# Plain gathers with VectorE adds, and projections by block of rows, at the start of the attention stage

**Profiler page.** One profiled execution on the slowest core, in us unless ns is written; L12 is line 12 of the kernel. 1 busy time (PEld: TensorE's weight loads), 2 busy tenths in 40 slices (PEclk: granted clock), 3 DMA queues, 4 the chain that ended last, 5 costly groups with the idle time before them and its releaser, 6 DMA issues. The chain is left out here.

```text
span 3096.3 us, 40580 instructions
## 1 busy us (share of the span) xinstructions
PE 2819.5 (91%) x14290; PEld 2195.3 (71%) x14290; DVE 1586.1 (51%) x2962; ACT 1179.0 (38%) x2353; POOL 715.0 (23%) x687
## 2 busy tenths in 40 slices
PE   6889988899799889999999999379999999999798
PEld 3655646556577689999999999257777777777554
DVE  5555656556544244444444444046666656666432
ACT  3323223232222144444444444045555555555311
POOL 0422314224143321111111111344133133111000
PEclk8989989899799999999999999689999999999899
DMA  9000000000200065655556564566355255230000
GB/s 348 31 1 1 1 0 0 0 1 1 85 14 14 18 221 187 207 190 196 200 178 200 189 203 165 150 155 150 109 136 151 69 149 139 96 109 28 28 27 27
DMA packets 182608, 322.95 MB, mean 104 GB/s; under 512 B 33248, under 2 KB 83168, under 8 KB 182208
## 3 DMA queue, kind: packets, MB, share of 16 engines
q1 hardware_dynamic: 136912, 228.89, 22.2%
q0 software_dynamic: 27136, 58.84, 8.3%
q10 hardware_dynamic: 18432, 33.56, 2.8%
HBM read 258.23 MB, written 80.25 MB: 109 GB/s over the span
## 5 line engine op out<-in xcount | busy, mean ns | idle before, releaser
L1277 PE MATMUL e_ps<-e_w_hi,e_x_hi 128*128 128x352 f32 x1024 | 354.5, 346 | 0.0
L1279 PE MATMUL e_ps<-e_w_hi,e_x_lo 128*128 128x352 f32 x1024 | 332.6, 325 | 0.0
L1278 PE MATMUL e_ps<-e_w_lo,e_x_hi 128*128 128x352 f32 x1024 | 330.6, 323 | 0.0
L1608 ACT ACTIVATE t_pr<-t_ps,t_nb,t_rs 128x128 f32<-128x128 f32 (+3 forms) x256 | 156.8, 616 | 262.6 <-DVE t_nb L1718 262.5
L1147 ACT ACTIVATE e_x_hi<-e_ps 128x512 fp32r<-128x512 f32 x128 | 76.4, 597 | 321.6 <-PE e_ps L1270 321.6
L1278 PEld LDWEIGHTS e_ps<-e_w_lo,e_x_hi 128*128 128x128 f32 x1024 | 193.7, 189 | 0.0
L1277 PEld LDWEIGHTS e_ps<-e_w_hi,e_x_hi 128*128 128x128 f32 x1024 | 193.6, 189 | 0.0
L1279 PEld LDWEIGHTS e_ps<-e_w_hi,e_x_lo 128*128 128x128 f32 x1024 | 192.1, 188 | 0.0
L1852 PE MATMUL t_ps<-t_w_hi,t_x_hi 128*128 128x512 f32 (+1 forms) x512 | 181.4, 354 | 6.9 <-ACT t_qr L1573 5.3
L1912 PE MATMUL t_ps<-t_kT,t_qT 128*128 128x512 f32 (+3 forms) x512 | 177.3, 445 | 2.8 <-issue 2.8
L501 PE MATMUL a_ps<-a_xnT,a_w_in 128*128 128x512 f32 x384 | 175.1, 620 | 0.0
(11 more groups left out here) (300 smaller groups left out, 6630.0 us busy)
## 6 DMA issues: line engine op xcount, KB each, us to landing
expert_rows<-e_yo ACTq DMA_DIRECT2D x128, 256.0 KB, 3.9
t_w_hi<-att_hi SPq DMA_DIRECT2D x32, 1024.0 KB, 5.4
t_w_lo<-att_lo SPq DMA_DIRECT2D x32, 1024.0 KB, 7.8
e_raw_g<-in_w_gate SPq DMA_DIRECT2D x32, 704.0 KB, 4.4
e_raw_u<-in_w_up SPq DMA_DIRECT2D x32, 704.0 KB, 4.3
e_raw_d<-in_w_down SPq DMA_DIRECT2D x32, 512.0 KB, 4.0
e_a_raw<-in_w_att SPq DMA_DIRECT2D x16, 640.0 KB, 9.2
att_hi<-e_a_hi SPq DMA_DIRECT2D x16, 640.0 KB, 6.6
```

What stands on the lines that cost most here:

```text
L1277: eng.matmul(out, hi, w_hi[w][:, q, k, :], start=(k == 0), stop=False)
L1278: eng.matmul(out, hi, w_lo[w][:, q, k, :], start=False, stop=False)
L1279: mm = eng.matmul(out, lo, w_hi[w][:, q, k, :], start=False, stop=(k == ks - 1))
L1608: ins = eng.activation(pr[:, (g * NU + u) % PRS, k * w:(k + 1) * w], ps[:, (g * NU + u) % 2, k * w:(k + 1) * w], ACT.Exp, bias=nb[:, c:c + 1],
```

**Starting point.**

| what | value |
| --- | --- |
| time, median of 3 | 3092.76 us (3089.21 to 3092.86) |
| the profiled execution: its time, its span | 3098.13 us, 3096.3 us |
| TensorE busy | 2819.5 us (91%) |
| VectorE busy | 1586.1 us (51%) |
| ScalarE busy | 1179.0 us (38%) |
| GpSimd busy | 715.0 us (23%) |
| mean granted clock of TensorE | 0.947 of full speed |

**Computes.**

```python
# mixture of experts: every token adds TOP_K = 6 rows of the experts' output
y_tok = ye[flat_idx, safe_pos] * vmask
y = jnp.sum(y_tok.reshape(T, TOP_K, D) * topk_w[..., None], axis=1)
...
x = x + _L0_ffn_ref(_layernorm(x), ...)
x = x + _L1_attn_ref(_layernorm(x), ...)
# attention: 16 query heads, 4 key/value heads, head size 128, causal
q = (x @ Wq.T).reshape(b, t, N_HEADS, HEAD_DIM).transpose(0, 2, 1, 3)
k = (x @ Wk.T).reshape(b, t, N_KV_HEADS, HEAD_DIM).transpose(0, 2, 1, 3)
v = (x @ Wv.T).reshape(b, t, N_KV_HEADS, HEAD_DIM).transpose(0, 2, 1, 3)
q = _qknorm(q, q_scale)
k = _qknorm(k, k_scale)
...
attn = jax.nn.softmax(scores, axis=-1)
out = jnp.einsum('bhts,bhsd->bhtd', attn, v)
```

**Modification.** For sequence 0 the six rows of a token are fetched by plain gathers, all six of a tile together, into buffers that are not yet used at that time (`pr`, `pT_hi`, `pT_lo`; room for two tiles), and VectorE adds them to `xs`. The fetches of tiles 2 and 3 wait until tiles 0 and 1 have been added. `START` now goes by tile: turn the rows, project keys and values, project queries, with the turn of a tile's queries one tile later. ScalarE, VectorE and TensorE follow that order. Sequences 1 to 3 keep the adding gathers.

```diff
-        START = [(TURN_X, t) for t in range(TPS)] + [(TAKE_KV, t) for t in range(TPS)] +\
-                [j for s in range(2, NU) for j in PLAN.get(s, [])]
+        START = [(TURN_X, 0), (TAKE_KV, 0), (TAKE_Q, 0),
+                 (TURN_X, 1), (TAKE_KV, 1), (TAKE_Q, 1), (TURN_Q, 0),
+                 (TURN_X, 2), (TAKE_KV, 2), (TAKE_Q, 2), (TURN_Q, 1),
+                 (TURN_X, 3), (TAKE_KV, 3), (TAKE_Q, 3), (TURN_Q, 2), (TURN_K, 0), (TURN_Q, 3)]
...
+        rows_in = [pr[:, :, :]] + [t[:, :, :, :].bitcast(F32).rearrange("p j h n -> p j (h n)") for t in (pT_hi, pT_lo)]
+
+        def row_in(t, k):
+            j = t % 2 * TOP_K + k
+            return rows_in[j // TPS][:, j % TPS, :]
...
             def add_row(b, t, k):
-                after(eng, y_added[t], (b * TOP_K + k) * 16)
+                after(eng, y_added[t], ((b - 1) * TOP_K + k) * 16)
...
+            def fetch(t):
+                after(eng, y_taken, t - 1)
+                for k in range(TOP_K):
+                    eng.indirect_dma_start(row_in(t, k), None, dr["ye"],
+                                           bass.IndirectOffsetOnAxis(ap=gsp[:, t, k:k + 1], axis=0)).then_inc(y_ld[t % 2], 16)
...
-            for k in range(TOP_K):
-                for t in range(TPS):
-                    add_row(0, t, k)
+            fetch(0)
+            fetch(1)
             for t in range(TPS):
                 root_x(0, t, t + 1, t + 1, chain)
+                if t + 2 < TPS:
+                    fetch(t + 2)
...
+            def add_rows(t, chain):
+                eng.wait_ge(y_ld[t % 2], (t // 2 + 1) * (16 * TOP_K))
+                for k in range(TOP_K):
+                    ins = eng.tensor_tensor(xs[:, t, :], xs[:, t, :], row_in(t, k), ALU.add)
+                    if k < TOP_K - 1:
+                        chain.done(ins)
+                ins.then_inc(y_taken, 1)
+                eng.wait_ge(y_taken, t + 1)
...
             for t in range(TPS):
+                add_rows(t, chain)
                 stats(0, t, chain)
                 if t > 0:
-                    normal(0, t - 1)
-                if t > 1:
-                    rows_low(0, t - 2)
-            normal(0, TPS - 1)
-            for t in range(TPS - 2, TPS):
+                    v_low(0, 0, t - 1)
+                normal(0, t)
+                if t > 0:
+                    sums_q(0, t - 1)
                 rows_low(0, t)
-            for t in range(TPS):
-                v_low(0, 0, t)
+            v_low(0, 0, TPS - 1)
             scale_k(0, 0)
-            for t in range(TPS):
-                sums_q(0, t)
+            sums_q(0, TPS - 1)
```

More of the change, by code:

```diff
@@ L1421, in attention @@
         y_added = [sem(f"y_added{t}") for t in range(TPS)]
+        y_ld, y_taken = [sem(f"y_ld{t}") for t in range(2)], sem("y_taken")
         ln_var, ln_sd, xn_ready, x_lo_ready = sem("ln_var"), sem("ln_sd"), sem("xn_ready"), sem("x_lo_ready")
@@ L1650, in _ @@
             eng.wait_ge(c_ld, 16)
-            for t in range(TPS):
-                rows_high(0, t)
-            for t in range(TPS):
-                copy_kv(0, 0, t)
-            for what, t in START[2 * TPS:]:
-                if what == TAKE_Q:
+            for what, t in START:
+                if what == TURN_X:
+                    rows_high(0, t)
+                elif what == TAKE_KV:
+                    copy_kv(0, 0, t)
+                elif what == TAKE_Q:
                     copy_q(0, 0, t)
@@ L1668, in _ @@
         def _(eng):
+            def add_rows(t, chain):
[6 more added lines that the diff above has]
+                eng.wait_ge(y_taken, t + 1)
             def stats(b, t, chain):
-                eng.wait_ge(y_added[t], (b + 1) * (16 * TOP_K))
+                if not isinstance(b, int) or b > 0:
+                    eng.wait_ge(y_added[t], b * (16 * TOP_K))
                 chain.done(eng.bn_stats(st6[:, t, :], xs[:, b * TPS + t, :]))
@@ L1981, in _ @@
             eng.wait_ge(prep, 2)
[L1982 to L1987, removed]
+            for what, t in START:
+                if what == TURN_X:
+                    turn_rows(0, t)
+                elif what == TAKE_KV:
+                    project_kv(0, 0, t)
+                elif what == TAKE_Q:
                     project_q(0, 0, t)
```

**Outcome.** The edit saved 0.75% of the run time.

The changed kernel takes 3067.35 us (median of 4, 3066.29 to 3069.53) against 3090.99 us of the kernel before, run beside it (median of 4). The ratio is 0.9925, with a 95% interval of 0.9908 to 0.9942: 18 to 28 us faster. The profiled execution took 3066.29 us, its span is 3064.5 us.

What follows compares the result with a forecast made beforehand. TensorE idles behind 24 adding gathers with DMA full at 265 GB/s, then a serial tail. Last rows near 2009 + 21 tail + 3 clock and joins = first bias 2033, 26 us earlier; predicted 3068 us, range 3056 to 3083.

Steps and rivals of the forecast that it cites:

- Plain rows cost half of adding rows: DMA engines during the gathers: a plain row costs about 0.08 us against 0.158, so some 15 us of all engines, not 30.
- GpSimd's share: GpSimd issuing the 24 gathers: 0.96 us per plain gather against 1.57 adding, with 0.3 of issue about 30 us against 48.
- The last rows at about 2009 us: End of the first sequence's gathers: last tile in at about 2009 us, between 2004 and 2020.
- the third and fourth fetch: Gathers of the later tiles: they wait for adds of VectorE, which costs some us.
- The tail of 21 us behind the last rows: From the last rows to the first softmax bias: about 21 us of serial work in place of 37.5.
- The terms named for it: Last tile's tail: adds 4.1, statistics to halves 6.1, projections 5.3 (8 at half clock), Q copy and turn 2.3, scores 2.
- The 37.5 us: Kernel before: serial time from the last rows (2021.9) to the first bias of the softmax (2059.4).
- The 3 us more for a cold clock and joins: Before the first bias: 3 us added to 2009 + 21 for a cold clock and joins, giving 2033.
- The rest only shifts: Attention after the first bias: bound by TensorE, so it should only shift.
- The feared loss of clock over the whole attention stage: TensorE over 1100 us of attention: granted clock falling 0.025 after a shorter pause would cost 28 us, ending at 3100.

**Why the prediction was right.**

**The main cause.** The attention stage began with some 54 us in which TensorE had nothing to do, followed by a serial chain of turns and projections for four tiles. The change makes the time from the stage's start to the first softmax bias 61.2 us instead of 87.5, 26.3 us less, against 23.6 us in the medians of the two kernels run side by side. Two halves make it up: the last tile's statistics come 9.6 us sooner (46.5 instead of 56.1 us) and the tail behind them is 16.7 us shorter (14.7 instead of 31.4). Neither edit does this alone. With the plain gathers and the old order of projections the kernel took 3079.15 us, 12.6 less than the kernel before in its 13 runs beside it (3091.72; on that base both edits together are worth 24.4); with the adding gathers and the new order it took 3091.0 us, the same as before. Inside the stage they are worth 11.1 and -3.4 us, together 7.7 of the 26.3. The other 18.6 us exist only when tiles arrive one after another and the order of projections makes use of it. The change as a whole brings that arrival: it fetches a tile's six rows together where the kernel before went round robin. Adding gathers that go tile by tile, with the new order behind them, were not run, so how much of the 18.6 us that arrival would give without plain gathers is not shown.

**Plain rows cost half of adding rows: held.** The prediction took 0.158 us for an adding packet and about 0.08 for a plain row, so 30 against 15 us of all 16 engines. The trace shows 34.1 and 16.8 us, and the rate during the gathers rose from 265 to 388 GB/s. The price of a plain row was taken from the packets of the weights; in the trace a plain packet takes as long as an adding one (0.172 and 0.176 us) but carries two rows. That the adding itself is the reason was shown by dropping the addition from the first sequence's 24 gathers and keeping all waits: the kernel took 3077.96 us, 13.8 less. That run changed the time in the DMA engines and GpSimd's instruction together, so it does not part the two. The Trainium skill, page "DMA: Bandwidth & Descriptors", section "Where 436 GB/s comes from", puts the ceiling of the ports at about 435 GB/s and says that between HBM and SBUF a core's share of HBM, about 358 GB/s, binds. The 388 GB/s here stay under the first and lie above the second.

**GpSimd's share: held.** A plain gather takes it 0.95 us, as forecast from the gathers of the expert stage (0.96), against 1.56 for an adding one.

**The last rows at about 2009 us: held within its range, 2.5 us late.** The forecast, 2009 us on the time of the trace before, is 37.1 us after the stage's start; they landed at 39.6 us. The prediction expected the third and fourth fetch to lose some time behind VectorE's adds: GpSimd waited 3.12 us for the first tile's statistics before it could go on, and with one add of six in place of all the last rows were in 1.9 us sooner. The DMA engines stayed at 370 GB/s or more until about 2007 us, as the weights filled the gaps; the last weights came at 2006.9 us, and behind them only the last gathers ran, at a falling rate.

**The tail of 21 us behind the last rows: held, as a sum.** The terms named for it add up to 19.8 us with the projections at the full clock and 22.5 us at half of it. From the first add of the last tile (2012.47) to the first bias (2031.48) it is 19.0 us, at the full clock: adds 4.3, from the statistics to both halves 5.1, projections 4.3, the rest 5.3. The projections of tiles 0 to 2 were hidden, as forecast. The 37.5 us that this was set against were counted in the kernel before from the rows of its first tile (2021.9 us); its last rows landed at 2027.1, 32.3 us ahead of the first bias. The forecast of the first bias does not use the 37.5.

**The 3 us more for a cold clock and joins: near in size, wrong reason.** The granted clock had risen to full at 1999.7 us, while the second tile was in work, and apart from 2013.4 to 2016.8 us, where VectorE was adding the last tile, it was full until past the first bias. The last tile's projections ran at 0.12 us a matmul of 256 columns, like those of the full clock before. What took the time was VectorE. It did the adds of a tile (4.3 us) and the small jobs of the tile before in one queue, between which it waited twice, 1.6 us in all, for GpSimd and ScalarE, and it came to the last tile 2.6 us after its rows had landed. With one add of six in its place the last statistics came 8.0 us sooner, 4.4 more than the tile's own adds explain (1.9 by the earlier rows, 2.6 by taking them at once), and then VectorE waited for the rows (1.54 us). In that run the clock did fall in the last tile's projections, from 2011.5 to 2014.9 us, and they took 5.8 us instead of 4.3; so the cold clock that was forecast can strike there, and in the changed kernel it missed them. The prediction had named VectorE only as a cause of later fetches, not as the engine that takes over the pace.

**The rest only shifts: nearly.** 1.4 us are given back 13 us after the first bias. There the granted clock falls to half for 3.4 us, where it stayed full in the kernel before:

```profile
2044.00:2048.00 4.00, 4.00 (x12) 2.69 (x11) 3.26 (x11) 1.64 (x5) 2.98 (x2) 0.57 1.09 307
```
```profile
2072.00:2076.00 4.00, 4.00 (x22) 3.11 (x21) 3.24 (x10) 1.64 (x5) 2.88 (x2) 1.00 1.09 305
```

The first row is of after, the second the same work of before: 12 matmuls in 4 us against 22. Why the clock fell there was not tested. The feared loss of clock over the whole attention stage did not come (a fall of 0.025, put at 28 us; on top of 3068 us that makes 3096, not the 3100 that was written). From the end of the first head group on the mean granted clock was 0.99 in both kernels, and the changed kernel gains another 1.9 us there, most of it where the clock stood at half for 3.4 us instead of 6.8.

**The forecast.** 3068 us were predicted, 3067.35 measured. The closeness owes something to luck. Counted from the stage's start, the first bias was forecast at 37.1 + 21 + 3 = 61.1 us and came at 39.6 + 2.6 + 19.0 = 61.2: rows 2.5 us late were made up by a tail 2 us shorter, VectorE's delay of 2.6 us stood where the prediction had put the clock, and the spread of the kernel before from run to run (3081.82 to 3097.35 us) is larger than any of them.

**What to carry to other kernels.**

When a stage starts behind a long transfer, look first at the order in which its pieces complete, and then at whether the work behind them is ordered by piece: here either alone was worth 12.6 and 0.7 us, both together 24.4, all against the same runs of the kernel before. An adding DMA saves VectorE's instructions but took twice the DMA time per row here, and 1.56 us of GpSimd in place of 0.95; with the DMA engines full and VectorE idle, plain gathers and adds on VectorE were the better trade. Once the transfer is faster, count what the adding engine has to do per piece, since it can become the next limit (here 2.6 us).

**What the runs showed of the hardware that was not expected.**

GpSimd's issue of a gather got slower while VectorE added two operands from SBUF. The timeline after:

```profile
1983.62 0.95 POOL L1507 DMA_INDIRECT t_pT_lo<-expert_rows,t_gsp  x1 [0.30 <-issue]
1983.97 2.87 DVE L1690 TENSOR_TENSOR xs<-xs,t_pr 128x512 f32<-128x512 f32 x4 [13.11 <-DMA t_pT_hi<-expert_rows,t_gsp]
1984.88 1.33 POOL L1507 DMA_INDIRECT t_pT_lo<-expert_rows,t_gsp  x1 [0.30 <-issue]
...
1992.93 0.96 POOL L1507 DMA_INDIRECT t_pr<-expert_rows,t_gsp  x1 [0.31 <-issue]
1993.39 1.41 DVE L1690 TENSOR_TENSOR xs<-xs,t_pT_hi 128x512 f32<-128x512 f32 x2
1994.19 1.44 POOL L1507 DMA_INDIRECT t_pr<-expert_rows,t_gsp  x1 [0.30 <-issue]
1994.83 2.87 DVE L1690 TENSOR_TENSOR xs<-xs,t_pT_lo 128x512 f32<-128x512 f32 x4
1995.93 1.14 POOL L1507 DMA_INDIRECT t_pT_hi<-expert_rows,t_gsp  x1 [0.30 <-issue]
```

The six gathers issued inside adds take 1.14 to 1.44 us, most others 0.95. The Trainium skill, page "SBUF — State Buffer", section "Who interferes with whom", says that a VectorE instruction with two SBUF inputs contends with a GpSimd instruction that reads SBUF; a gather that fetches its row numbers from SBUF would fit that. The same section infers that such an add does not stall the making of DMA descriptors, while here the gather's instruction grew by 0.2 to 0.5 us. The other traces go with it: with plain gathers and the old order the five that began inside adds took 1.15 to 1.40 us; with one add of six none began inside an add, and the later twelve took 0.95 to 1.00 us, save one of 1.27 us that began while VectorE scaled a tile (TENSOR_SCALAR). Which port or unit the two share was not tested. In the changed kernel it cost nothing that the end shows, since VectorE came to the last rows 2.6 us after they had landed.
